# The second layer's edges repeat the update network per edge, and the dense update runs in halves beside edges and gates

## The diff under test

The stage `nodes0` is gone. Its first half (mean, centring, normalising and transposing x, per chunk) becomes a "unit" beside a group of `edges0`, stored in DRAM, and so do the duplicate counts of the source keys and the edge features' part of the gate's product, which `edges1` did. `edges1` gathers the raw sums from agg, not finished rows; it loads each edge's own spilled h and centred x and runs the update network for both ends of its 512 edges. The dense update of half a chunk runs beside each group of `edges1` and each group of `gates`. Sums over equal keys are taken as f32 products, no longer as three bf16 parts, and in `gates` sigmoid comes from exp and log without a reciprocal.

```diff
@@ edges0_vector: the unit (VectorE) @@
+                await_(dve, s_csp, 16 * g)
+                nc.vector.tensor_tensor(gcb, gc[:, :, :], ... b_upd2 ..., ALU.add).then_inc(s_gcb, 1)
                 if not known(g) or g > 0:
                     msg(1 - b, g - 1)
-                    low(g - 1)
+            def unit(k, kb, kc):
+                rows = xw[:, kb, :, 0:D]
+                dve.wait_ge(s_ax[kb], 16 * (kc + 1))
+                link(nc.vector.reduce_sum(ast[:, 0, :], rows, X))
+                nc.vector.tensor_scalar(m1[:, bass.ds(k * J, J)], ast[:, 0, :], 1.0 / D, None, ALU.mult)
+                link(nc.vector.tensor_scalar(ast[:, 1, :], ast[:, 0, :], 1.0 / D, None, ALU.mult))
+                nc.vector.tensor_tensor(ac0[:, kb, :, :], rows, bc(ast[:, 1, :]), ALU.subtract).then_inc(s_ac0, 1)
+                dve.wait_ge(s_krs, 16 * (k + 1))
+                await_(dve, s_ccross, 2 * k - 1)
+                for j in range(GT):
+                    ins = nc.vector.tensor_scalar(cs[:, 0, j, :], krs[:, half:half + HALF],
+                                                  kcolf[:, 1, bass.ds(k * GT + j, 1)], None, ALU.is_equal)
+                for j in range(2 if known(k) and k == 0 else 0, GT):
+                    ins = nc.vector.tensor_scalar(cs[:, 1, j, :], krs[:, half:half + HALF],
+                                                  kcolf[:, 1, bass.ds(k * GT + j - 2, 1)], None, ALU.is_equal)
+                ins.then_inc(s_csame, 1)
+                dve.wait_ge(s_asq, k + 1)
+                nc.vector.reduce_sum(ast[:, 2, :], asq, X).then_inc(s_ass, 1)
+                dve.wait_ge(s_csame, k + 1)
+                for j in range(GT):
+                    link(nc.vector.tensor_tensor_reduce(out=same_out[:, 0:n], in0=cs[:, 0, j, 0:n], ...))
+                for h in range(2):
+                    if not (known(k) and k == 0 and h == 0):
+                        dve.wait_ge(s_ccross, 2 * k + h)
+                        link(nc.vector.tensor_tensor(ccnt[:, 0, 2 * h:2 * h + 2], ..., bank[4][:, 2 * h:2 * h + 2], ALU.add))
+                    nc.vector.tensor_scalar(alive[:, h, :], ..., ALU.is_equal).then_inc(s_calive, 1)
+                ...
+                dve.wait_ge(s_astd, k + 1)
+                link(nc.vector.reciprocal(ast[:, 4, :], ast[:, 3, :]))
+                await_(dve, s_atp, 2 * k)
+                nc.vector.scalar_tensor_tensor(out=ah0, in0=ac0[:, kb, :, :], ...).then_inc(s_ah0, 1)
+                await_(dve, s_acd[kb], 16 * kc)
+                nc.vector.tensor_tensor(acb[:, kb, :, :], ac0[:, kb, :, :], bcd(b_upd2[:, 0:D]), ALU.add).then_inc(s_acb, 1)
@@ where units run: two a group in groups 9 to 14, one a group from 15, three behind the last @@
+            for g in range(LEAD - 1, STEADY + 1):
+                group(g // 2, g % 2, g)
+                for k in units(g):
+                    unit(k, k % 2, k // 2)
+            with dve.Fori(STEADY // 2 + 1, GROUPS // 2) as u:
+                for b in range(2):
+                    group(u, b, u * 2 + b)
+                    unit(u * 2 + b - 3, 1 - b, u - 2 + b)
@@ edges0_tensor: the unit (TensorE) @@
+            def unit(k):
+                if not known(k) or k > 0:
+                    turn(k - 1)                  # 8 transposes of the unit before
+                pe.wait_ge(s_eas, 16 * (k + 1))
+                await_(pe, s_teo, k)
+                nc.tensor.matmul(bank[7][:, :], w_gatee[:, :], eas[0:D, :], start=True, stop=True).then_inc(s_tem, 1)
+                if not known(k) or k > 0:
+                    cross(k, 0)
+                cross(k, 1)
@@ edges0_tensor: sums over equal keys @@
-                        for part in range(3):
-                            ins = nc.tensor.matmul(bank[3][:, D * i:D * i + D], same[...], gparts[:, 0, part, j, :], ...)
+                        ins = nc.tensor.matmul(bank[3][:, D * i:D * i + D], same[...], gmsg[:, b, j, :], ...)
@@ edges1_tensor @@
             def group(u, b, g):
+                turn(u, b, g)                    # 4 transposes of gathered sums
+                update_turn(pe, g, b, u)         # 4 transposes, dense half
                 if not known(g) or g > 0:
+                    update_second(pe, g - 1)     # 8 matmuls, 65 columns
+                first(u, b, g)                   # 2 matmuls, 512 columns
+                if not known(g) or g > 0:
+                    back(g - 1)                  # 4 transposes
+                update_first(pe, g, b, u)        # 2 matmuls, 512 columns
+                second(g)                        # 8 matmuls, 64 columns
+                if not known(g) or g > 0:
+                    gate(g - 1)                  # 1 matmul, 512 columns
@@ edges1_gpsimd @@
-                await_(pool, s_eh, g - 1)
+                await_(pool, s_eagt, g - 1)
...
-                    pool.indirect_dma_start(gx[:, b, k, 0:D], None, ctab, ...)
+                    pool.indirect_dma_start(ga[:, b, k, :], None, agg, ...)
@@ gates_tensor @@
             def group(u, b, g):
+                update_turn(pe, d, p, c)
+                update_second(pe, d - 1)
                 if not known(g) or g + 2 < GROUPS:
                     turn(b, g + 2)
...
                 sums(b, g)
+                update_first(pe, d, p, c)
```

More of the change, by code:

```diff
@@ L276, in build, with units @@
         assert CHUNKS % (LEAD - 2) == 0 and CHUNKS == GROUPS and LEAD % 2 == 1 and CATCH % 2 == 0
-        s_astep = sem("s_astep")
+        s_hsp = sem("s_hsp")
+        s_csp = sem("s_csp")
+        s_gcb = sem("s_gcb")
+        s_ax = [sem(f"s_ax{b}") for b in range(2)]
+        s_krs = sem("s_krs")
+        s_eas = sem("s_eas")
+        s_ac0 = sem("s_ac0")
+        s_asq = sem("s_asq")
+        s_ass = sem("s_ass")
+        s_astd = sem("s_astd")
+        s_ah0 = sem("s_ah0")
+        s_acb = sem("s_acb")
+        s_atp = sem("s_atp")
+        s_aht = sem("s_aht")
+        s_ahd = sem("s_ahd")
+        s_acd = [sem(f"s_acd{b}") for b in range(2)]
+        s_tem = sem("s_tem")
+        s_teo = sem("s_teo")
+        s_tsp = sem("s_tsp")
+        s_csame = sem("s_csame")
+        s_ccross = sem("s_ccross")
+        s_calive = sem("s_calive")
+        s_csidx = sem("s_csidx")
         s_stage = sem("s_stage")
         tots = big[:, 0:GROUPS * GT * D].rearrange("p (j d) -> p j d", d=D)
+        def units(g):
+            if g < LEAD:
+                return []
+            if g < STEADY:
+                return [2 * (g - LEAD), 2 * (g - LEAD) + 1]
+            return [g - STEADY + 2 * CATCH] if g < GROUPS else list(range(GROUPS - STEADY + 2 * CATCH, CHUNKS))
+        rows_of = lambda t, g: t[bass.ds(g * P, P), :]
         def edges0_indices(sp, u, b, g):
@@ L337, in edges0_sync @@
                         zero_nsum(c)
-            with sp.Fori(STEADY // 2, GROUPS // 2) as u:
-                edges0_indices(sp, u, 1, u * 2 + 1)
-                load(0, u * 2)
+            for g in range(STEADY, STEADY + 4):
+                period(g // 2, g % 2, g)
+                zero_nsum(g - 1)
+            with sp.Fori(STEADY // 2 + 2, GROUPS // 2) as u:
+                period(u, 1, u * 2 + 1)
                 zero_nsum(u * 2)
-                edges0_indices(sp, u + 1, 0, u * 2 + 2)
-                load(1, u * 2 + 1)
+                period(u + 1, 0, u * 2 + 2)
                 zero_nsum(u * 2 + 1)
@@ L347, in edges0_sync @@
             zero_tail(nsum, s_znsum)
+            late = [k for g in (GROUPS - 1, GROUPS) for k in units(g)]
+            spill(GROUPS - 2)
+            spill(GROUPS - 1)
+            for k in late:
+                unit_load(k, k % 2)
+                unit_store(k - 1, 1 - k % 2)
+            unit_store(CHUNKS - 1, 0)
         def edges0_gpsimd(pool):
@@ L482, in edges0_vector @@
             group(GROUPS // 2, 0, GROUPS - 1)
             msg(0, GROUPS - 1)
-            low(GROUPS - 1)
+            for g in (GROUPS - 1, GROUPS):
+                for k in units(g):
+                    unit(k, k % 2, k // 2)
         def edges0_scalar(act):
[L487 to L493, removed]
@@ L530, in group, with turned, unit @@
                 nc.scalar.activation(ghid[:, :], bank[1][:, :], ACT.Relu, bias=b_msg1[:, :]).then_inc(s_hid, 1)
+            def turned(k):
+                await_(act, s_ahd, 16 * k)
+                for h in range(2):
+                    act.wait_ge(s_atp, 2 * k + h + 1)
+                    nc.scalar.copy(aht[:, h, :], bank[5 + h][:, :]).then_inc(s_aht, 1)
+            def unit(k, kb):
+                act.wait_ge(s_ac0, k + 1)
+                await_(act, s_ass, k)
+                nc.scalar.activation(asq, ac0[:, kb, :, :], ACT.Square).then_inc(s_asq, 1)
+                if not known(k) or k > 0:
+                    turned(k - 1)
+                act.wait_ge(s_tem, k + 1)
+                await_(act, s_tsp, 16 * k)
+                nc.scalar.activation(teo, bank[7][:, :], ACT.Identity, bias=b_gate[:, :]).then_inc(s_teo, 1)
+                act.wait_ge(s_ass, k + 1)
```

(241 more changed lines are left out.)

804 lines of the change are left out of this document (363 added, 441 removed).

## What the kernel has to compute

```python
h = relu(layernorm(x))
# layer 0: messages over edges, then a dense update of every node
messages   = mlp(concat(h[src], h[dst], edge_attr_32))      # 160 -> 128 -> 64
aggregated = segment_sum(messages, dst, N)
x = x + mlp(concat(h, aggregated))                          # update: 128 -> 128 -> 64
h = relu(layernorm(x))
# layer 1: gated convolution
total = concat(h[src], h[dst], edge_attr_64)
gated = weighted_bn(total @ W + b, edge_weight)             # moments over all edges
msg   = sigmoid(gated[:, :64]) * softplus(gated[:, 64:])
s     = weighted_bn(zeros(N, 64).at[src].add(msg), node_vec)
x = x + softplus(h + s)
```

## Where the time went without the edit

| | |
|---|---|
| median of 3 runs | 2701.92 us |
| profiled execution | 2707.28 us, span 2705.5 us |
| busy: PE, DVE, ACT, POOL | 1572.7, 1626.5, 1062.8, 1777.1 us |
| moved by DMA | 333.58 MB |
| chain that ended last | PE 30%, DVE 9%, issue 9%, DMA 8%, POOL 6%, ACT 3% |

### Its profile

The page is one execution under the profiler, slowest core; times in us unless marked ns, Lnnn a source line. Parts: engine busy times, 40 slices in busy tenths (PEclk is TensorE's granted clock), DMA queues, the critical chain, the costliest instruction groups (busy, mean ns, idle before and its releaser), DMA issues.

```text
span 2705.5 us, 38701 instructions
## 1 busy us (share of the span) xinstructions
PE 1572.7 (58%) x9414; PEld 986.3 (36%) x9414; DVE 1626.5 (60%) x4399; ACT 1062.8 (39%) x2015; POOL 1777.1 (66%) x1333
## 2 busy tenths in 40 slices
PE   3622443444344299999944555444555455597776
PEld 2311222222222177777722221211345444224443
DVE  4522334333433399999957777777777777216666
ACT  1211122122212188888821111111343433357787
POOL 6677777777777566666557777777388888403333
PEclk9555555555555599999965555555555656699999
DMA  8733333333333356666633333333244444587787
GB/s 295 240 77 55 60 73 73 72 61 73 73 73 76 59 166 183 182 184 182 178 87 83 82 85 83 83 85 85 45 49 49 50 49 48 148 280 277 279 291 260
DMA packets 290794, 333.58 MB, mean 123 GB/s; under 512 B 197008, under 2 KB 198256, under 8 KB 290768
## 3 DMA queue, kind: packets, MB, share of 16 engines
q1 hardware_dynamic: 209232, 294.47, 34.8%
q0 software_dynamic: 81536, 38.81, 13.7%
HBM read 217.24 MB, written 115.91 MB: 123 GB/s over the span
## 4 chain that ended last, share of the span: by engine, by line
PE 30%; DVE 9%; issue 9%; DMA 8%; POOL 6%; ACT 3%; DVEq 1%; POOLq 0%; ACTq 0%; SPq 0%
PE bank L840 6%; PE bank L847 6%; POOL nsum_table L1178 5%; DMA nsum_table<-gtot,sidx 5%; PE bank L1075 4%; PE bank L1076 4%; PE bank L834 3%; PE bank L1462 3%; DMA big<-centred_table 3%; DVE same L984 2%; PE bank L1067 2%; DVE same L980 1%; DVE gh L990 1%; PE bank L1646 1%; ACT ght L1042 1%
## 5 line engine op out<-in xcount | busy, mean ns | idle before, releaser
L933 POOL DMA_INDIRECT gx<-centred_table,gidx x392 | 403.3, 1029 | 147.9 <-issue 117.4
L352 POOL DMA_INDIRECT gx<-x,gidx x392 | 388.3, 991 | 138.0 <-issue 105.7
L1178 POOL DMA_INDIRECT nsum_table<-gtot,sidx x196 | 318.8, 1626 | 110.0 <-ACT gtot L1283 57.3
L368 POOL DMA_INDIRECT agg_table<-gtot,sidx x196 | 315.9, 1612 | 88.6 <-issue 74.1
L569 PE MATMUL bank<-ident,gh 128*128 128x128 f32 x196 | 54.7, 435 | 421.2 <-DVE gh L470 421.2
L444 DVE COPY wsrc<-gx 128x4 f32 (+1 forms) x49 | 10.1, 205 | 442.3 <-DMA gx<-x,gidx 442.2
L1552 POOL TENSOR_TENSOR big<-big,m 128x1024 f32<-128x1024 f32 x49 | 95.1, 1942 | 268.0 <-DVE big L1578 153.2
L847 PEld LDWEIGHTS bank<-w_upd,big 128*128 128x128 f32 x1568 | 205.8, 191 | 93.3 <-issue 87.7
L840 PE MATMUL bank<-big,w_upd 128*128 128x512 f32 x392 | 201.8, 597 | 4.4 <-ACT big L782 4.4
L1067 PE MATMUL bank<-ident,gh 128*128 128x128 f32 x196 | 54.6, 434 | 254.7 <-DVE gh L990 254.7
L675 POOL TENSOR_TENSOR big<-big 128x1024 f32<-128x1024 f32 x49 | 93.9, 1915 | 163.3 <-DVE big L705 163.3
(11 more groups left out here) (174 smaller groups left out, 4158.9 us busy)
## 6 DMA issues: line engine op xcount, KB each, us to landing
big<-nsum_table SPq DMA_DIRECT2D x98, 512.0 KB, 4.6
big<-x SPq DMA_DIRECT2D x49, 520.0 KB, 4.0
agg_table<-big SPq DMA_DIRECT2D x49, 512.0 KB, 4.5
nsum_table<-big SPq DMA_DIRECT2D x49, 512.0 KB, 4.4
big<-agg_table SPq DMA_DIRECT2D x49, 512.0 KB, 5.3
centred_table<-big SPq DMA_DIRECT2D x49, 512.0 KB, 2.9
big<-centred_table SPq DMA_DIRECT2D x49, 512.0 KB, 5.2
out<-big SPq DMA_DIRECT2D x49, 512.0 KB, 4.0
```

The source lines that it names most:

```text
L352: pool.indirect_dma_start(gx[:, b, k, :], None, x, bass.IndirectOffsetOnAxis(gidx[:, b, k:k + 1], 0)).then_inc(s_gx[b], 16)
L368: pool.indirect_dma_start(agg, bass.IndirectOffsetOnAxis(sidx[:, b, k:k + 1], 0), gtot[:, b, k, :], None, compute_op=ALU.add).then_inc(s_s ...
L933: pool.indirect_dma_start(gx[:, b, k, 0:D], None, ctab, bass.IndirectOffsetOnAxis(gidx[:, b, k:k + 1], 0)).then_inc(s_ex[b], 16)
L1178: pool.indirect_dma_start(nsum, bass.IndirectOffsetOnAxis(psidx[:, slot, k:k + 1], 0), ptot[:, slot, k, :], None, compute_op=ALU.add).then ...
```

## A guess before measuring

It took VectorE's chain to set the first pass, and priced the second pass and gates by TensorE's work: -405 + 240 + 95 + 130 = +60 us, so 2760 us, range 2590 to 2930.

## On the chip

Run time went up by 24.1%.

The changed kernel takes 3353.8 us (median of 4 runs, 3345.36 to 3355.84) against 2700.54 us for the kernel before (median of 4): 24.1% slower, ratio 1.2406, 95% interval 1.2371 to 1.2441. The profiled execution has a span of 3343.6 us, 638 us more than before.

A forecast was written before the change was run, and what follows sets the result against it.

The forecast's parts named there:

- Gates: a half chunk and sixteen f32 products come, about 11 us: Gates: reciprocal and bf16 parts go, a half chunk and f32 products come; 8.3 us a group becomes about 11, +130 us.
- VectorE's chain sets 23 to 25 us a group of the first pass, +240 us: First edge pass: VectorE's work with the new unit sets the group, 18.0 us before, 23 to 25 after; +240 us.
- The groups with two units: First edge pass: six groups carrying two units take about 40 us each, part of the +240 us.
- the three late units: First edge pass: three units run behind the last group, counted in the +240 us without a price of their own.
- Second edge pass, 13 us a group, +95 us: Second edge pass: TensorE gets some 11 us of full-clock work a group; with waits 13 us, 11.0 before, +95 us.
- The dense update disappears as a stage, -405 us: Between the two edge passes: the dense update of some 405 us goes as a stage, its work returning elsewhere; -405 us.
- The other side: First edge pass: TensorE gets the full clock, the unit stops waiting, 20 us a group, 2600 us; chance of faster 0.36.

## Afterwards

### Why the prediction had the direction and missed the size

The forecast was 2760 us, slower by 60, with 2930 as its upper end; the kernel took 3354, slower by 653.

**The main cause.** In the gates of the changed kernel TensorE ran at half clock throughout: 1.2 GHz, a granted clock of 0.50, though it was busy 82% of the time. A group took 20.5 us, some 8 before, and the gates 985 us, 392 before. What held the clock down was a wait in each group, with the f32 products of the sums playing a part: VectorE first added up the dense half, for which it had to wait for TensorE, and only then formed the messages for which TensorE waits, so that TensorE stood still for 3.1 us and once more for 0.8 us. With that one addition moved behind the messages, the values unchanged, the clock was 0.98, a group took 10.2 us and the kernel 2858.7 us: 495 of the 653 us came back. At half clock the closed gap could have given 3.05 us in each of 49 groups, 150 us; the rest, an estimate of 345 us, is the clock. With the order left as it was and two idle 512-column products put into the gap, the clock was 0.89 and the kernel took 3035.4 us, 318 us less with more work.

The Trainium skill's "TensorE: Matmul & The Clock Gate" says in Part 1 that half rate is the default, which sustained activity releases. The traces agree on the two levels (two records of 512 f32 columns in 2.02 or 1.02 us), but not on the release: here 12.2 us of TensorE work without a pause, more than half of it f32 products of 64 columns, each with a weight load of its own, stayed at 0.50 in every group. How much of this the gaps do and how much the thin products is open, since taking away either raised the clock: 0.98 with the gap closed, and 0.78, with 2952.9 us, with these products in bf16 and the gap left.

**"Gates: a half chunk and sixteen f32 products come, about 11 us."** This term failed: +593 us, not +130. The forecast doesn't say for which clock its 11 us stand; they are near what the stage took once the full clock was granted (10.2 us). But the profile before gave no ground for that clock: the gates ran at 0.58 then, with TensorE busy for 205 of 390 us. And it looked at engines one by one. The diff shows the loop: the addition that waits for TensorE stands ahead of the messages in VectorE's program, and TensorE's next products wait for those.

**"VectorE's chain sets 23 to 25 us a group of the first pass, +240 us."** The mechanism was right, the size was not: a group with one unit took 28.5 us on average, and the first pass grew by 453 us (48 us past the 405 that the dense update had cost). The mis-sized part is the wait. The forecast had 8.1 us of VectorE's work in the old group and 12.5 in the unit, 20.6 in all, so its 23 to 25 left 2.4 to 4.4 us for waits; in a group of 28.7 us the work was 18.8 and the waits 9.9. It named the counts of equal source keys across a group's halves, which VectorE waits for, without a price: twice 1.87 us of f32 products of one-hots (the 0/1 matrices of the compares). The f32 sums over equal keys, 3.68 us where the bf16 parts had taken 1.46, were not in it at all. And 4.0 of the 9.9 us were a wait for a square that ScalarE could have done sooner, had it not stood behind work that waits for TensorE; no run moved it. The groups with two units came out as forecast, at 39.6 to 42.1 us for some 40. The sum was off too: 34 single groups at 5 to 7 us over 18.0, and six double ones at 40 where the trace before has 18 to 29, give some 250 to 320 us before the three late units, not 240. With one-hots and messages in one bf16 part (the lower parts of the messages left out) such a group took 22.6 us and the kernel 3104.5 us, 249 us less, and VectorE's waits in the unit went from 9.7 to 3.8 us.

**"Second edge pass, 13 us a group, +95 us."** Too high: 1 us more in all. TensorE was busy 91% of the time at a granted clock of 0.95 and kept within the time that GpSimd's gathers need anyway: these waited 0.3 us for TensorE in the whole pass.

**"The dense update disappears as a stage, -405 us."** Right, the stage is gone; that the exchange as a whole can gain with the same sums is not shown. With the addition moved in the gates alone the kernel took 2858.7 us, still 161 us more than the kernel before beside it. With bf16 products in both places as well it took 2601 us, 96 us less than the kernel before, but without the lower parts of the messages, and the kernel before was not run without them. What this does show is that neither gathering raw sums nor the update in halves is by itself what made the kernel 653 us slower.

**The other side** was that TensorE would be granted the full clock beside the first pass. It was not (0.51). That the clock could be missing in the gates was the case that the forecast never priced, and by the estimate of 345 us it alone was worth as much as its whole range of 340 us.

### What to carry to other kernels

A stage's price on TensorE is two prices, and the full-clock one may be used only where the rows of that stage, or a loop just as tight, show the clock; write down both when work moves to a stage that had half. When work of one engine is put beside another stage, walk the loop of waits over all engines in program order: an operation that waits for the late result should stand behind the one that feeds the next products. A busy share tells nothing about this: 82% busy at half clock had room for half the time.

### What the runs showed of the hardware

Adding work made a kernel faster: two products that nobody reads, 98 in all, took 318 us off, by the clock. Not expected either: 16 f32 products of one-hots cost 7.07 us at half clock and 3.76 at full, and in the reordered gates they cost no time at all: a group took 10.2 us with them, at a granted clock of 0.98, and 10.1 in bf16, at 0.76.

The column of the granted clock can mislead at the start of a trace. In the changed kernel it reads 1.00 up to about 340 us, while 512-column f32 records there took 1116 to 1138 ns on average. In the gates, at 0.50, they took 1114, and in the second pass, at 0.95, mostly 592 to 648. So it was half clock; it is the durations that tell.

"Perfetto Trace Analysis" of the Trainium skill says, under Identifying the Most-Contended Engine, that TensorE's busy share from matmuls is no measure of how near it is to its peak. The gates agree: the same products took 82% of 20.5 us or 87% of 10.2 us.
